# Four tiles of a one-hot move from GpSimd to VectorE, and other engines wait on VectorE's step counters in place of seven extra semaphores

## The diff under test

The last 4 of the 17 tiles of the attention's one-hot are made by one VectorE instruction (`hot_tail`) between `others` and `carried`; GpSimd makes 13. The counter `at["step"]` now starts one round higher, and ScalarE and TensorE wait for a number on it (or on `flag_step`) where VectorE raised `seg_ready`, `passed_on`, `res_ready`, `fade_ready` and `whole_ready`; `acc_free` and `pk_free` of the attention are replaced by counters that rise anyway. Some `then` become `mark`. In the last step VectorE decodes the first two chunks of the second layer, and takes the reciprocal of the first group of denominators, ahead of the last merge, and the bias `bo` is loaded at the 7th chunk into a tile of its own.

```diff
+        HOT_TAIL = 4
+        BO_AT = 6
+        STEPS, FLAG_STEPS = 2 * len(Q_GROUPS) + 9, 5
+        SEG_STEP, PASSED_STEP, RES_STEP, LINKED_STEP = STEPS - 7, STEPS - 4, STEPS - 1, FLAG_STEPS - 1
...
 # SyncE
+                if isinstance(g, int) and g == BO_AT:
+                    sp.dma_start(bo_rows[:, :], io["bo"].partition_broadcast(WIN)).then_inc(bias_in, 16)
...
-            sp.dma_start(bias[0][:, :], io["bo"].partition_broadcast(WIN)).then_inc(bias_in, 16)
...
 # GpSimd, one_hot
-                for t in range(CT):
+                for t in range(CT - HOT_TAIL):
...
 # ScalarE, weights
-                act.wait_ge(res_ready, g + 1)
+                act.wait_ge(at["step"], g * STEPS + RES_STEP)
...
-                act.wait_ge(fade_ready, g + 1)
+                act.wait_ge(at["step"], g * STEPS + STEPS)
...
 # TensorE, add_messages and attend
-                    pe.wait_ge(at["acc_free"], g + 1)
+                    pe.wait_ge(merge_step, (g + 1) * MERGE)
...
+                elif t == CT - HOT_TAIL:
+                    pe.wait_ge(hot_tail_ready, g + 1)
...
-                pe.wait_ge(whole_ready, g + 1)
+                pe.wait_ge(flag_step, g * FLAG_STEPS + LINKED_STEP)
...
-                pe.wait_ge(seg_ready, g + 1)
+                pe.wait_ge(at["step"], (g + 1) * STEPS + SEG_STEP)
...
-                hold(pe, "pe", passed_on, g + 1)
+                hold(pe, "pe", at["step"], (g + 1) * STEPS + PASSED_STEP)
...
 # VectorE, node_hot
-                dve.wait_ge(ohT_ready, g + 1)
-                dve.sem_inc(at["pk_free"], 1)
...
 # VectorE, flags
-                dve.sem_inc(whole_ready, 1)
+                scanned()
...
 # VectorE, merge
-                st.seen(st.n)
-                dve.sem_inc(at["acc_free"], 1)
...
 # VectorE, attend
-                st.then(dve.tensor_tensor_scan(line(over)[:, ::-1], ...))
-                dve.sem_inc(seg_ready, 1)
-                flags(g + 1, 1 - b)
+                seg_made = st.mark(dve.tensor_tensor_scan(line(over)[:, ::-1], ...))
+                flags(g + 1, 1 - b, lambda: st.seen(seg_made))
...
-                st.then(dve.tensor_tensor_scan(from_right[:, 0:128][:, ::-1], ...))
-                st.seen(st.n - 1)
-                dve.sem_inc(passed_on, 1)
+                st.mark(dve.tensor_tensor_scan(from_right[:, 0:128][:, ::-1], ...))
...
+                hot_tail(b)
                 dve.wait_ge(carry_turned, g + 1)
...
-                st.then(dve.tensor_tensor(res[:, :, :], sc[:, :, :], top, ALU.subtract))
-                dve.sem_inc(res_ready, 1)
+                res_made = st.mark(dve.tensor_tensor(res[:, :, :], sc[:, :, :], top, ALU.subtract))
                 dve.wait_ge(faded_ready, g + 1)
-                st.then(dve.tensor_tensor(fade[:, :], ...))
-                dve.sem_inc(fade_ready, 1)
+                st.mark(dve.tensor_tensor(fade[:, :], ...))
...
+            def hot_tail(b):
+                t0, k = CT - HOT_TAIL, HOT_TAIL
+                dve.tensor_tensor(oh[:, b, t0:CT, :], iota[:, 0:WIN].unsqueeze(1).to_broadcast([128, k, WIN]),
+                                  loc[:, b, t0 + 1:CT + 1].unsqueeze(2).to_broadcast([128, k, WIN]), ALU.is_equal).then_inc(hot_tail_ready, 1)
...
             def attend_last(g, b, i):
                 merge_former(g, b, i)
                 dve.wait_ge(at["acc_ready"], g + 1)
                 messages(g, b, [(t, 4) for t in range(0, TT, 4)], tail_ready)
+                for n in range(2):
+                    decode(ag, n, n, 0)
+                window_dens(0)
                 merge(g + 1, 1 - b)
```

More of the change, by code:

```diff
@@ L183, in build @@
         zero = sb("zero", [128, 1])
+        bo_rows = sb("bo_rows", [WIN, D])
         wide = [ctx.enter_context(nc.psum_tensor(f"wide{i}", [128, HALF], F32)) for i in range(2)]
@@ L229, in node_sems @@
         def node_sems(p, *more):
-            return {n: sem(f"{p}_{n}") for n in ("turn_ready", "turn_free", "col_ready", "sum_ready", "out_ready", "out_free", "step", *more)}
-        s1, s3, s5 = node_sems("qk", "row_ready", "k_ready"), node_sems("wo", "sum_free", "q_step"), node_sems("fin", "row_free", "sum_free")
+            return {n: sem(f"{p}_{n}") for n in ("turn_ready", "col_ready", "sum_ready", "out_ready", "out_free", "step", *more)}
+        s1, s3, s5 = node_sems("qk", "turn_free", "row_ready", "k_ready"), node_sems("wo", "turn_free", "sum_free", "q_step"), node_sems("fin", "row_free", "sum_free")
         store1 = [sem("store1_0"), sem("store1_1")]
@@ L252, in chunk_sems @@
         def chunk_sems(p):
-            s = {n: sem(f"{p}_{n}") for n in ("pk_free", "idx_ready", "decode", "oh_ready", "step",
-                                              "acc_free", "acc_ready", "out_free")}
+            s = {n: sem(f"{p}_{n}") for n in ("idx_ready", "decode", "oh_ready", "step",
+                                              "acc_ready", "out_free")}
+            if p == "ag":
+                s["pk_free"], s["acc_free"] = sem("ag_pk_free"), sem("ag_acc_free")
             ready = "den_ready" if p == "at" else "out_ready"
@@ L267, in build @@
         q_free = sem("q_free")
+        hot_tail_ready = sem("hot_tail_ready")
         ohT_ready, wide_free, q_ready = sem("ohT_ready"), sem("wide_free"), sem("q_ready")
         rows_scaled, merge_step, acc_scaled, tail_ready, act_tail_ready = (sem(n) for n in ("rows_scaled", "merge_step", "acc_scaled", "tail_ready", "act_tail_ready"))
[L270 to L273, removed]
+        act_msg_ready, msg_ready, exp_ready, msgs_free = (sem(n) for n in ("act_msg_ready", "msg_ready", "exp_ready", "msgs_free"))
+        flag_step, whole_turned, whole_kept = (sem(n) for n in ("flag_step", "whole_turned", "whole_kept"))
+        ends_turned, carry_turned = sem("ends_turned"), sem("carry_turned")
+        faded_ready, others_ready, alpha_turned, alpha_ready = (sem(n) for n in ("faded_ready", "others_ready", "alpha_turned", "alpha_ready"))
         Q_GROUPS = [(t, min(2, CT - t)) for t in range(0, CT, 2)]
@@ L394, in load_list @@
                 first = sp.value_load(chunk_i[0:1, j, 0, bass.ds(g + LAG, 1)], min_val=0, max_val=E)
-                hold(sp, "sp", s["pk_free"], g + 1)
+                if j > 0:
+                    hold(sp, "sp", ag["pk_free"], g + 1)
+                elif not isinstance(g, int) or g >= 2:
+                    hold(sp, "sp", ohT_ready, g - 1)
                 sp.dma_start(pk[:, b, 1:CT + 1], sorted_tab[j][bass.ds(first + 1, CAP), :].rearrange("(p t) o -> p (t o)", p=128)).then_inc(list_in[b] if j == 0 else s["pk_in"][b], 16)
@@ L459, in attend_last @@
                 sp.wait_ge(stored_keys[1], 16)
-                hold(sp, "sp", at["pk_free"], g + 3)
+                hold(sp, "sp", ohT_ready, g)
+                hold(sp, "sp", at["decode"], g * 4 + 4)
+                hold(sp, "sp", at["idx_ready"], g + 1)
                 for n in range(2):
@@ L798, in _ @@
                 pe.sem_inc(s["sum_free"], 2)
+            for s in (s1, s3):
+                pe.sem_inc(s["turn_free"], 2)
             for s in (s1, s3, s5):
-                pe.sem_inc(s["turn_free"], 2)
                 pe.sem_inc(s["out_free"], 2)
             pe.sem_inc(s1["out_free"], STAGES - 2)
+            pe.sem_inc(ag["pk_free"], 2)
+            pe.sem_inc(ag["acc_free"], 1)
             for s in (at, ag):
-                pe.sem_inc(s["pk_free"], 2)
-                pe.sem_inc(s["acc_free"], 1)
                 pe.sem_inc(s["out_free"], 1)
@@ L812, in _ @@
             pe.sem_inc(msgs_free, 1)
+            pe.sem_inc(hot_tail_ready, 1)
             pe.sem_inc(q_free, 2)
@@ L1316, in late_hot, with flags @@
                                   loc[:, b, 1:CT + 1].unsqueeze(2).to_broadcast([128, CT, WIN]), ALU.is_equal).then_inc(ag["oh_ready"], 1)
-            def flags(g, b):
-                st = Steps(flag_step, g, 5)
+            def flags(g, b, scanned=lambda: None):
+                st = Steps(flag_step, g, FLAG_STEPS)
                 here = loc[:, b, 1:CT + 1]
@@ L1327, in flags @@
                 st.then(dve.tensor_scalar(linked[:, b, :], linked[:, b, :], 1.0, BIG, ALU.subtract, ALU.mult))
-                dve.sem_inc(whole_ready, 1)
+                assert st.n == LINKED_STEP
+                scanned()
                 st.then(dve.tensor_copy(pen[:, 0:SEGS].rearrange("p (h t) -> p h t", h=H)[:, :, 1:CT], same[:, b, 1:CT].unsqueeze(1).to_broadcast([128, H, CT - 1])))
@@ L1340, in _ @@
             dve.wait_ge(step, steps[0])
-            dve.sem_inc(res_ready, 1)
-            dve.sem_inc(fade_ready, 1)
+            dve.sem_inc(at["step"], STEPS)
             dve.sem_inc(others_ready, 1)
@@ L1384, in attend @@
             def attend(g, b, i):
-                st = Steps(at["step"], g, 2 * len(Q_GROUPS) + 9)
+                st = Steps(at["step"], g + 1, STEPS)
                 node_hot(g, b)
@@ L1418, in attend @@
                 st.then(dve.tensor_tensor_scan(line(seg_max), pen[:, 0:SEGS], line(sc), -BIG, ALU.add, ALU.max))
```

(36 more changed lines are left out.)

## What the kernel has to compute

```python
h = jnp.maximum(_layernorm(x), 0.0)
q = (h @ Wq + bq).reshape(N, DH, NH); k = (h @ Wk + bk).reshape(N, DH, NH); v = k
scores = jnp.einsum('edh,edh->eh', q[rows], k[cols])
m = jax.ops.segment_max(scores, rows, num_segments=N)
ex = jnp.exp(scores - m[rows])
attn = ex / jax.ops.segment_sum(ex, rows, num_segments=N)[rows]
out = jax.ops.segment_sum(attn[:, None, :] * v[cols], rows, num_segments=N)
x = x + out.reshape(N, HIDDEN) @ Wo + bo
...
h = jnp.maximum(_layernorm(x), 0.0)
agg = jax.ops.segment_sum(h[src], dst, num_segments=N)
x = x + h @ W1.T + b1 + (agg / deg[:, None]) @ W2.T + b2
```

## Where the time went without the edit

| | us |
|---|---|
| time, median of 3 runs | 1799.32 |
| the profiled execution: its own time, and its span | 1798.1, 1796.2 |
| PE, DVE, ACT, POOL busy over the span | 1519.2, 1430.6, 1155.2, 1125.8 |
| from 300 to 1050 us (most of the chunks of the attention): PE, DVE, ACT, POOL busy | 616.97, 681.18, 682.49, 631.52 of 750.00 |
| from 1050 to 1190 us (the last chunk, and the change to the Wo stage): PE, DVE, ACT, POOL busy | 114.80, 82.77, 70.74, 49.01 of 140.00 |
| POOL's idle time put down to "issue" at its gathers, 300 to 1050 us | 100.1 |

### Profiler output for the unedited kernel

How to read it: one execution, slowest core, us unless ns; L and a number is a source line. 1 busy time by engine, 2 the same in 40 slices (tenths; PEclk the granted TensorE clock), 3 DMA queues, 4 the chain that set the end, 5 groups by cost and what they waited for, 6 DMA issues and landing times.

```text
span 1796.2 us, 22773 instructions
## 1 busy us (share of the span) xinstructions
PE 1519.2 (85%) x5301; PEld 968.4 (54%) x5301; DVE 1430.6 (80%) x2551; ACT 1155.2 (64%) x3820; POOL 1125.8 (63%) x1346
## 2 busy tenths in 40 slices
PE   4999965788787888888888787895999999999998
PEld 2444424676676666667667675343444444444443
DVE  6999984999898989899899894477577767777773
ACT  3555435799998989989899995243444444444442
POOL 0000007888888888888888881244777777777773
PEclk9999986999999999999999998997999999999999
DMA  9322228675655756657566563935778888877884
GB/s 206 96 88 86 86 84 247 163 209 152 197 180 161 214 151 191 189 163 214 149 191 191 163 185 89 236 99 147 222 232 232 237 236 236 236 232 233 234 233 141
DMA packets 133313, 324.73 MB, mean 181 GB/s; under 512 B 42025, under 2 KB 42275, under 8 KB 133161
## 3 DMA queue, kind: packets, MB, share of 16 engines
q0 software_dynamic: 70240, 229.93, 44.2%
q1 hardware_dynamic: 62920, 93.17, 18.9%
HBM read 283.86 MB, written 39.16 MB: 180 GB/s over the span
## 4 chain that ended last, share of the span: by engine, by line
POOL 26%; PE 20%; issue 18%; DMA 15%; DVE 12%; ACT 8%; SPq 1%; DVEq 0%; POOLq 0%; ACTq 0%
POOL late_rows L541 22%; PE wide L855 13%; DMA arena<-ktab,idx 10%; ACT nodes L697 7%; PE sums L911 3%; POOL arena L541 3%; DMA h2tab<-node 2%; DVE nodes L1411 1%; PE wide L850 1%; DMA w_sb<-Wk 1%; DMA near_lists<-node_tab 1%; PE wide L868 1%; DVE nodes L1402 1%; POOL oh L565 1%; PE wide L940 1%
## 5 line engine op out<-in xcount | busy, mean ns | idle before, releaser
L697 ACT ACTIVATE nodes<-arena,nodes 128x64 f32<-128x64 f32 x2840 | 683.4, 332 | 0.1
L541 POOL DMA_INDIRECT arena<-ktab,idx x425 | 430.0, 1012 | 137.6 <-issue 108.1
L911 PE MATMUL sums<-nodes,oh 128*125 128x260 f32 x1768 | 448.8, 395 | 56.1 <-DVE nodes L1359 56.1
L541 POOL DMA_INDIRECT late_rows<-h2tab,idx x425 | 403.9, 950 | 132.8 <-issue 132.8
L855 PE MATMUL wide<-w_sb,node 128*125 128x512 f32 x1000 | 460.4, 604 | 8.4 <-ACT node L767 6.0
L911 PEld LDWEIGHTS sums<-nodes,oh 128*125 128x125 f32 x1768 | 331.0, 192 | 117.3 <-DVE nodes L1359 64.5
L940 PE MATMUL wide<-q_win,ohT 125*128 125x512 f32 x850 | 279.4, 454 | 67.2 <-DVEq L1410 37.0
L855 PEld LDWEIGHTS wide<-w_sb,node 128*125 128x125 f32 x1000 | 184.3, 191 | 215.0 <-issue 199.3
L1402 DVE TENSOR_TENSOR nodes<-wide,arena 128x1024 f32<-128x1024 f32 (+1 forms) x225 | 257.8, 1155 | 31.1 <-issue 25.6
L940 PEld LDWEIGHTS wide<-q_win,ohT 125*128 125x128 f32 x850 | 213.3, 303 | 92.3 <-DVEq L1410 47.0
L1411 DVE TENSOR_REDUCE nodes<-nodes 128x16 f32<-128x1024 f32 (+1 forms) x225 | 256.5, 1149 | 0.0
(11 more groups left out here) (187 smaller groups left out, 1330.3 us busy)
## 6 DMA issues: line engine op xcount, KB each, us to landing
near_lists<-node_tab SPq DMA_DIRECT2D x27, 531.2 KB
q_win<-qtab SPq DMA_DIRECT2D x26, 448.0 KB
qtab<-q_win SPq DMA_DIRECT2D x17, 448.0 KB
arena<-ktab,idx POOLq DMA_INDIRECT x425, 6.1
late_rows<-h2tab,idx POOLq DMA_INDIRECT x425, 3.8
h2tab<-node POOLq DMA_DIRECT2D x25, 250.0 KB, 2.8
node<-h2tab SPq DMA_DIRECT2D x26, 224.0 KB
attn_tab<-kept_sums SPq DMA_DIRECT2D x25, 227.5 KB
```

The source lines that it names most:

```text
L541: gp.indirect_dma_start(into[:, b, t, :], None, tab, bass.IndirectOffsetOnAxis(ap=idx[:, b, t:t + 1], axis=0)).then_inc(s["rows_in"][b][PA ...
L697: last = act.activation(msgs[:, t, h // HH, h % HH * DH:(h % HH + 1) * DH], rows[:, 1 - b, t, h * DH:(h + 1) * DH], ACT.Copy, scale=den_in ...
L911: last = pe.matmul(halves[:, u, :], oh[:, 1 - b, t, :], rhs[side][:, t, u, :], start=t == 0, stop=t == CT - 1)
```

## A guess before measuring

The prediction took GpSimd's full queue of gathers and one-hots to bound the attention's chunks. From 1799 us it took 46 us, 41 us in 24 chunks and 5 us at the attention's end, giving 1753 us, range 1736 to 1778 us.

## On the chip

The kernel now needs 2.5% less time.

The kernel after takes 1752.05 us (1750.73 to 1755.89, 8 runs) against 1798.5 us (1794.96 to 1801.09, 8 runs): a ratio of 0.9747, with a 95% interval of 0.9735 to 0.9759, or 45.5 us less by the ratio. The profiled execution has a span of 1747.3 us against 1796.2 us.

What follows compares the result with a forecast made beforehand.

Steps and rivals of the forecast that it cites:

- GpSimd is the limit of an attention chunk, although VectorE and ScalarE are busier: Attention chunks: GpSimd's gathers and one-hots fill 300 to 1050 us, about 33 us a chunk; VectorE waits for rows.
- 2.4 us come off GpSimd, and the other engines' floors eat a part: 1.7 us a chunk, 41 us in all: Attention chunks: GpSimd loses four 593 ns tiles, 2.4 us; slower floors leave 1.7 us for each of 24 chunks, 41 us.
- The new instruction costs 0.6 to 0.7 us on VectorE: VectorE, on the chain to the exponentials: one added instruction of 500 columns takes 0.6 to 0.7 us.
- VectorE takes 31 us where it doesn't wait for rows, and about seven gaps go, 1.0 us a chunk or more: VectorE's chunk: 31 us with step gaps when not waiting for rows; losing about seven 0.21 us gaps saves 1.0 us or more.
- 5 us at the end of the attention: After the last chunk: earlier first denominators and bias end TensorE's wait for GpSimd's scaling, saving 5 us.
- The way to slower, VectorE as the real limit with 0.65 us more in each chunk, 1815 us: Attention chunks: dropped gaps were hidden, VectorE's new instruction adds 0.65 us to each of 25, 1815 us; slower: chance 0.03.

Runs made afterwards that it cites:

- after, 6 tiles on VectorE: The kernel after with HOT_TAIL 6 in place of 4, so VectorE makes 6 one-hot tiles: 1744.03 us, ratio 0.9697 to the kernel before.

## Afterwards

### Why the prediction was right

Forecast were 1753 us (1736 to 1778); measured are 1752.05 us. The main cause is the one that was named: GpSimd's queue was the limit of a chunk, and four one-hot tiles taken from GpSimd alone, with nothing else changed, brought the kernel from 1798.78 to 1755.49 us. That the number came out within 1 us is in part luck, as the second and fourth point show. A floor below is the least time that an engine needs for a chunk when it waits for no other. Step by step:

- **GpSimd is the limit of an attention chunk, although VectorE and ScalarE are busier.** Right, and the main cause of the result. From 300 to 1050 us of the kernel before, VectorE was busy 681 us and ScalarE 682 us of 750, GpSimd only 632 us; but 100.1 of GpSimd's 118.8 us idle are issue gaps of 0.30 us between one gather and the next, and its longest wait for another engine at a gather is 0.9 us. With the four tiles taken from GpSimd and given to nobody, the kernel took 1755.49 us in place of 1798.78. With all the rest of the change and the four tiles left on GpSimd, it took 1794.28 us. (The Trainium skill, "Perfetto Trace Analysis", section "Identifying the Most-Contended Engine", looks for the bottleneck by occupancy, the time spent executing slices. By that number it would be ScalarE or VectorE; the two runs show that here it wasn't, since the gaps between GpSimd's gathers don't count as executing.)
- **2.4 us come off GpSimd, and the other engines' floors eat a part: 1.7 us a chunk, 41 us in all.** The amount is right: 32.45 us a chunk became 30.81, 39.4 us in 24 chunks. The 1.7 us were a judgement and no sum of terms, and the reason given holds for the smaller part. With nobody making the four tiles, the kernel after took 1739.96 us and nearly every chunk ran at ScalarE's floor, 29.84 us, where the kernel before took 31.9 us a chunk without its first interval; so ScalarE's floor takes some 0.3 us of the 2.4. The rest, about 0.5 us a chunk or 12 us in all, is what the new VectorE instruction costs, and the traces put it down to gathers of GpSimd that last longer while it runs. The prediction has no such term.
- **The new instruction costs 0.6 to 0.7 us on VectorE.** It lasts 0.66 us. Its price for the kernel is 11 to 12 us with the old semaphores (1767.48 against 1755.49 us), where VectorE is the limit, and about as much with the counters (1752.05 against 1739.96 us), where it comes through late gathers.
- **VectorE takes 31 us where it doesn't wait for rows, and about seven gaps go, 1.0 us a chunk or more.** The 31 us were too high: with the old semaphores and GpSimd relieved, VectorE takes 30.22 us without the new instruction and 30.75 us with it. The size of the gaps was about right. With the counters and without the new instruction, a chunk of 29.83 us holds 1.0 us in which VectorE waits for ScalarE and TensorE, so its own work takes some 28.9 us, 1.3 us less than 30.22 (an estimate from one chunk). But little of that reaches the time: the counters bring nothing as long as GpSimd makes all 17 tiles (32.61 us a chunk), and 9.4 us, or 0.4 us a chunk, once the tiles have moved (1767.48 to 1758.12 us), since behind VectorE stand ScalarE at 29.84 us and the gathers.
- **5 us at the end of the attention.** Right. The reciprocal of the first denominators came ahead of the last merge; from that merge to the next stage's first sum it took 10.1 us in place of 15.3, and with the old end put back the kernel took 1758.12 us, 5.4 us more by the ratios.
- **The way to slower, VectorE as the real limit with 0.65 us more in each chunk, 1815 us.** It didn't come about: with only the four tiles moved, the most adverse form of that case, the kernel took 1767.48 us.

By the ratios the tiles are worth 32.2 us, the counters behind them 7.9 us and the new end 5.4 us. These are three steps of one chain of kernels, so they add up to the 45.5 us by construction; the order matters, since the counters' gain is there only behind the move.

### What to carry to other kernels

Add an engine's issue gaps to its busy time before calling another one the bottleneck: here the engine with the lowest busy share of three set the pace, because 0.30 us of issue stood between one gather and the next. Shortening the waits of an engine that waits for rows anyway only lengthens that wait (21.3 us became 41.8); the same edit pays once the limit has moved to it, so judge such edits again after each change of the limit. Where work is moved so that several engines' floors meet, expect less than the full relief: 2.4 us off the limiting engine gave 1.6. And look at what the moved work does to the engine that it was taken from.

### What the runs showed of the hardware

Some gathers of GpSimd that run at the same time as certain VectorE instructions last longer. From the timelines of GpSimd and VectorE, 300 to 1000 us, all gathers that took over 1.1 us where nearly all take 0.95, with their excess over 0.95 us, by the VectorE instruction that they overlap:

```
kernel                             chunks  under ohT   under messages  under hot_tail  others  sum
before                             22      16.3 us     6.1 us          -               -       22.4 us
before, 13 tiles, nobody makes 4   23      18.7        9.9             -               -       28.6
after, 13 tiles, nobody makes 4    23      14.8        8.1             -               -       22.9
after                              23      19.1        11.2            5.9             0.4     36.6
before, 4 tiles on VectorE         22      14.8        11.1            13.4            -       39.3
after, 6 tiles on VectorE          23      17.0        14.1            18.5            -       49.6
```

Not every gather that overlaps such an instruction is longer: of 30 that overlap `hot_tail` in the kernel after, 13 took over 1.1 us and 17 did not. A case of it in the kernel after, timeline of POOL:

```profile
800.69 1.46 POOL L555 DMA_INDIRECT arena<-ktab,idx  x1 [0.31 <-issue]
802.46 0.95 POOL L555 DMA_INDIRECT arena<-ktab,idx  x1 [0.30 <-issue]
803.71 1.89 POOL L555 DMA_INDIRECT arena<-ktab,idx  x1 [0.30 <-issue]
```

The first of these would have ended at 801.64 us; `hot_tail` began at 801.42 and ended by 802.09, and the gather ended at 802.15. The third was issued under `ohT` (803.42 to 804.75 us) and took twice its time. The VectorE multiplications and reductions of 1024 columns, which fill most of a chunk, and the merge's addition of 512 columns, which began inside 20 gathers of the kernel before and 23 of the kernel after, lengthened none: of two inputs they read at most one from SBUF. The 36.6 us of the kernel after against 22.9 us where nobody makes the four tiles are 0.6 us a chunk, or 14 us; the two kernels differ by 12 us. This fits the finding that with the counters the instruction costs its time through late rows; it is argued from the two traces, and no run moved the instruction to another place to show it alone.

The Trainium skill, "SBUF — State Buffer", section "Who interferes with whom", says that a VectorE instruction with two SBUF inputs contends with a GpSimd instruction that reads SBUF, and one with at most one such input, outside the two-port modes, does not. The traces agree on both for the multiplications, `hot_tail` and the merge, by the numbers above. `ohT` reads one list from SBUF and lengthened gathers all the same; whether it runs in such a mode no run here shows. The same section infers that a `tensor_tensor` does not hold up the making of descriptors; the gather of 1.46 us in place of 0.95 under `hot_tail`, and 13.4 us of such excess in 22 chunks with the tiles alone moved, show an indirect gather held up under one.

With this excess GpSimd's queue can be added up for a whole chunk, an estimate. A gather takes 1.25 us from start to start (0.95 and 0.30), 17 of them 21.25 us; the one-hot takes 9.82 us with 17 tiles and 7.53 us with 13, here in the kernels before and after:

```profile
853.02 9.82 POOL L565 TENSOR_SCALAR oh<-iota,loc 128x125 f32<-128x125 f32 x17
```

```profile
335.08 7.53 POOL L579 TENSOR_SCALAR oh<-iota,loc 128x125 f32<-128x125 f32 x13
```

| kernel | gathers + one-hot + excess, us a chunk | measured, without the first interval |
|---|---|---|
| before | 21.25 + 9.82 + 1.0 = 32.1 | 31.9 |
| after | 21.25 + 7.53 + 1.6 = 30.4 | 30.3 |
| after, nobody makes 4 | 21.25 + 7.53 + 1.0 = 29.8 | 29.7; 29.84 between exponentials |

By this estimate GpSimd still sets the mean length of a chunk in the kernel after, with gathers that have become longer, although more than half of the chunks run at ScalarE's 29.84 us. Without VectorE's instruction its queue falls just to ScalarE's pace. Which engine makes a given chunk late was not settled further.
